# Gate projections of an attention stage with the gate weights held in TensorE and the activations streamed, and one engine for a rounding step

## The chip, the core and the metric

The kernel runs on one core of one Trainium2 chip. The metric is device time in microseconds (us): the median of several executions. The core has a matrix engine (TensorE, PE in the profile; PEld is its weight load, LDWEIGHTS), VectorE (DVE), ScalarE (ACT), GpSimd (POOL) and SyncE (SP), which here only issues DMAs. Each engine runs its own queue in order and waits on semaphores. Matmul results go to PSUM (8 banks); everything else lies in SBUF, most of it in one tensor named `arena`, at offsets written out by hand.

## What is computed

Sixteen batches of 256 tokens with 256 features (4 heads of 64). First an mLSTM-like cross attention whose queries are the normalised x and whose keys and values are the context, then a feed-forward block with simulated quantisation:

```
x = x + attention(layernorm(x), ctx, ctx, gate kernels, biases, scale)
x = x + ffn(layernorm(x), w_gate, w_up, w_down)

# in attention
g  = concat([q, k, v]) @ gate_kernel + bias          # input and forget gates, 4 heads each
qk = einsum('bhsd,bhtd->bhst', qh, kh) / sqrt(64)    # scores
# log_sigmoid and cumsum of the forget gates, running maximum, decay D, (qk * D) @ v, normalised

# in ffn
up = act_qdq(x @ dq(w_up).T);  gate = act_qdq(x @ dq(w_gate).T)
gate = act_qdq(gate * fixed_qdq_u16(sigmoid(gate)))
o = act_qdq(gate * up)                               # act_qdq rounds to 16-bit integers of a scale
return o @ dq(w_down).T                              # taken from the maximum of the whole tensor
```

Each `act_qdq` needs a maximum over the whole tensor before anything can be rounded.

## The kernel before

The order of each engine's work is written out by hand, engine by engine; semaphores are counters, and the buffers are few. The stages that matter here:

**Stage 1 (first 77 us): gates and scores.** For each batch n:

- DVE takes the layernorm statistics (`stats`, `stats_join`), POOL the inverse root (`rstd1`), and DVE writes the normalised query into one of two buffers `q_nat` (`norm_q`, L1078). It waits for `q_trans`, so that it can be two batches ahead of PE's transposes at most. From batch step 5 on, `step_with_weights` puts one of 12 parts of the dequantisation of the feed-forward weights (L1105, L1100, L1111, L1113, L1116) between these. Step b holds `norm_q(b - 1)`, and the last step is b = 16.
- PE transposes the query (`transposes`, L857, 4 blocks, ready when `q_ready` says so), and ACT copies it from PSUM to one of two buffers `q_t` (`evac_query`, L635).
- PE computes the gates (L874). Context and query are the held operand, 128 tokens at a time, and the 12 columns of `gate_w_mat` (4 input gates, 4 forget gates, and 4 columns that average the head's values) are streamed: 2 halves x 4 pieces of the contraction = 8 matmuls of 12 columns. ACT copies 24 columns out (`evac_gates`, L642).
- PE computes the scores (L886), 8 matmuls with a contraction of 64 each, four of them 256 and four 128 columns wide; neighbouring ones use the lower and the upper 64 rows of the array. ACT copies them out (`evac_scores`, L649).

PE's order is transposes(n+1), gates(n), scores(n). A matmul on float32 operands leaves two LDWEIGHTS and two MATMUL records in the trace (a transpose leaves one of each).

**Between stages 1 and 2.** When all gates are there (`gates_evac`), DVE adds the bias (L1145); log-sigmoid, cumulative sum, transposition and running maximum follow (`run_max`, `m_scan`). SP stores `run_max` (L428), and loads it back spread over partitions (L436, `load_max`), two batches ahead. POOL masks it (L539), ACT takes the exponentials (L697), DVE multiplies by the scores (L1220). Meanwhile PE transposes the weights (L911), ACT scales them (L666), and DVE splits them in two float16 parts (L1138, L1140). The first four context loads for the values (`load_v`, L420) stand in SP's queue right behind the loads of stage 1, ahead of the store of `run_max`.

**Combine stage (391.1 to 447.4 us).** Eight chunks k of 3 pairs j of tiles, 128 x 1024 elements each. The gate is rounded (times `INV_GS`), the up value is rounded (`quant_up`, L782, on ACT), their product is taken in integers, and its absolute maximum goes to `omax`. The work is split so: ACT rounds the gate of pairs 1 and 2 (L809) and of pair 0 in the last two chunks (`ACT_GATES`, L811); DVE rounds the gate of pair 0 otherwise (L1470). DVE multiplies pair 0 (L1478), POOL pairs 1 and 2 (L617). DVE takes all maxima (L1464). After the last, PE and DVE spread the maximum over all partitions, and the down projection (L1016) starts.

## Time and profile before

| | us |
|---|---|
| median of 3 runs (523.19 to 539.71) | 523.77 |
| profiled execution | 523.52 |
| its span, first to last instruction | 521.8 |
| PE busy, share | 374.7, 72% |
| DVE busy, share | 403.4, 77% |
| ACT busy, share | 298.9, 57% |
| POOL busy, share | 236.9, 45% |

No engine is busy all the time: the kernel is a row of stages separated by maxima over everything, and each stage has a bound of its own. So the shares say little, and the stretches of the trace have to be read one by one. Times below are us from the start of the span; durations of a group are means in ns where the column says so. "Idle" before an instruction names what ended the wait.

### The profile page before, as it was taken

The page shows a single profiled execution, that of the slowest core. Times are in us where ns is not written, and L with a number is a line of the kernel's source. Part 1 is how long each engine was busy: PE and PEld are TensorE (multiplying, and loading weights), DVE is VectorE, ACT ScalarE, POOL GpSimd, SP SyncE. Part 2 cuts the span into 40 slices and gives each one's busy share as a digit, 9 for nine tenths or more (in the row PEclk, how much of TensorE's full clock was granted, in tenths as well). Part 3 has the DMA queues.
Part 4 walks back from the last instruction along what each step waited for, and adds up shares of the span by engine and source line. Part 5 has one row for each costly group of instructions (what it writes and reads, how often), then busy time and mean ns, then how long its engine had stood idle before and what let it go on. Part 6 is the DMA issues. An engine that isn't in the chain of part 4 may idle for free.

```text
span 521.8 us, 7658 instructions
## 1 busy us (share of the span) xinstructions
PE 374.7 (72%) x2228; PEld 274.8 (53%) x2228; DVE 403.4 (77%) x735; ACT 298.9 (57%) x434; POOL 236.9 (45%) x192
## 2 busy tenths in 40 slices
PE   0999995787787878528999999999500000399997
PEld 0999983787686767413444443333200000288886
DVE  3499718689999999973656549999999999856561
ACT  1356567665656465343554469999939990443320
POOL 2233202389899999620000007777759995000000
PEclk9999998555555555556999999999955555599999
DMA  7980002245452351100000002430323300224241
GB/s 269 403 249 1 0 1 87 82 120 162 126 157 102 100 157 44 41 40 1 0 0 0 0 1 121 196 166 1 133 108 121 121 0 0 80 82 144 99 161 80
DMA packets 27655, 49.00 MB, mean 94 GB/s; under 512 B 17968, under 2 KB 19696, under 8 KB 26096
## 3 DMA queue, kind: packets, MB, share of 16 engines
q1 hardware_dynamic: 27632, 48.73, 27.1%
q8 instruction: 10, 0.16, 0.1%
q14 instruction: 13, 0.11, 0.1%
HBM read 33.98 MB, written 14.75 MB: 93 GB/s over the span
## 4 chain that ended last, share of the span: by engine, by line
PE 41%; DVE 35%; issue 9%; POOL 6%; ACT 5%; DMA 2%; DVEq 1%; SPq 0%; POOLq 0%; ACTq 0%
PE psum L983 14%; PE psum L1016 13%; PE psum L874 6%; PE psum L886 5%; POOL head_gain L558 5%; DVE umax L1378 4%; DVE omax L1464 3%; DVE gsmax L1403 3%; DVE arena L1220 3%; DVE arena L1478 3%; DVE arena L1470 2%; DVE floor_n L1209 2%; PE psum L857 2%; DVE wg_area L1408 2%; DVE sumsq L1225 2%
## 5 line engine op out<-in xcount | busy, mean ns | idle before, releaser
L604 POOL TENSOR_TENSOR arena<-arena,wg_area 128x1024 int32 x24 | 56.8, 2365 | 101.2 <-DVE wg_area L1408 101.2
L947 PE MATMUL psum<-arena 128*128 128x66 f32 x256 | 68.9, 424 | 24.9 <-POOL arena L531 19.1
L947 PEld LDWEIGHTS psum<-arena 128*128 128x128 f32 x256 | 61.7, 331 | 30.2 <-issue 27.0
L983 PE MATMUL psum<-arena,wu_parts 128*128 (+1 forms) x288 | 66.1, 380 | 4.1 <-ACT arena L779 3.5
L1016 PE MATMUL psum<-wd_parts,arena 128*128 128x256 f16 x576 | 65.5, 279 | 4.5 <-DVE arena L1521 4.5
L983 PE MATMUL psum<-arena,wg_area 128*128 (+1 forms) x288 | 65.0, 390 | 3.3 <-DVE arena L1363 3.3
L1016 PEld LDWEIGHTS psum<-wd_parts,arena 128*128 128x128 f16 x576 | 57.5, 100 | 12.5 <-issue 4.7
L848 PE MATMUL psum<-ident,red 128*128 128x128 f32 x6 | 2.5, 410 | 76.0 <-DVE red L1341 59.5
L1371 DVE TENSOR_REDUCE gmax<-arena (+1 forms) x24 | 29.3, 1220 | 28.3 <-ACT arena L766 28.3
L983 PEld LDWEIGHTS psum<-arena,wg_area 128*128 128x128 f16 x288 | 28.7, 100 | 39.4 <-issue 7.2
L983 PEld LDWEIGHTS psum<-arena,wu_parts 128*128 128x128 f16 x288 | 27.0, 97 | 42.7 <-ACT arena L779 9.0
L836 ACT ACTIVATE arena<-arena,sc 128x1536 int16<-128x1536 int32 x15 | 22.9, 1570 | 45.2 <-DVE arena L1521 27.6
L617 POOL TENSOR_TENSOR arena<-arena 128x1024 int32<-128x1024 int32 (+1 forms) x16 | 44.9, 2846 | 5.0 <-ACT arena L809 5.0
L766 ACT ACTIVATE arena<-psum 128x1024 f32 (+1 forms) x24 | 24.6, 1024 | 34.0 <-PE psum L983 34.0
L848 PEld LDWEIGHTS psum<-ident,red 128*128 128x128 f32 x6 | 1.0, 166 | 78.0 <-issue 63.8
L725 ACT ACTIVATE arena<-arena,shift,rstd 128x256 f32<-128x256 f32 (+1 forms) x32 | 17.5, 594 | 42.1 <-DVE shift L1268 42.1
L950 PE MATMUL psum<-arena 128*128 128x66 f32 x128 | 40.6, 421 | 0.0
L1530 DVE SCALAR_TENSOR_TENSOR arena<-psum,sc,arena 128x256 f32<-128x256 f32 x32 | 15.4, 482 | 28.9 <-PE psum L1016 28.3
L539 POOL TENSOR_SCALAR_AFFINE_SELECT arena<-arena 128x512 f32<-128x512 f32 x16 | 21.6, 1351 | 34.7 <-DMA arena<-running_max 34.7
L697 ACT ACTIVATE arena<-arena,a_nat 128x256 f32<-128x256 f32 x64 | 27.3, 498 | 14.4 <-POOL arena L541 9.4
L950 PEld LDWEIGHTS psum<-arena 128*128 128x128 f32 x128 | 35.0, 333 | 0.0
L649 ACT ACTIVATE arena<-psum 128x1024 f32 (+3 forms) x32 | 24.2, 807 | 14.2 <-PE psum L886 14.2
(148 smaller groups left out, 884.6 us busy)
## 6 DMA issues: line engine op xcount, KB each, us to landing
arena<-running_max SPq DMA_DIRECT2D x16, 512.0 KB, 3.8
up_spill<-arena SPq DMA_DIRECT2D x4, 1536.0 KB, 5.1
arena<-up_spill SPq DMA_DIRECT2D x4, 1536.0 KB, 6.7
arena<-x SPq DMA_DIRECT2D x8, 512.0 KB, 6.7
arena<-ctx_t SPq DMA_DIRECT2D x4, 1024.0 KB, 7.8
arena<-ctx_nat SPq DMA_DIRECT2D x16, 256.0 KB, 5.2
x_spill<-arena SPq DMA_DIRECT2D x8, 512.0 KB, 2.7
arena<-x_spill SPq DMA_DIRECT2D x8, 512.0 KB, 4.1
```

What stands on the lines that cost most here:

```text
L558: pool.tensor_tensor(head_gain[:, s, :], head_var[:, s, :], minus_half[:, :], ALU.pow).then_inc(gain_ready, 1)
L604: pool.tensor_tensor(int_pair(c, j), int_pair(c, j), sigq[j], ALU.mult).then_inc(gs_ready, 1)
L617: pool.tensor_tensor(int_pair(up_slot, j), int_pair(gate_slot, j), int_pair(up_slot, j), ALU.mult).then_inc(o_rest, 1)
L697: last = act.activation(decay[s][:, place(h) * SEQ:(place(h) + 1) * SEQ], max_bc[s][:, h, :], ACT.Exp, bias=a_col(0, n, h), scale=-1.0)
L766: act.activation(slot_pair(slot, j), bank_pair[j], ACT.Copy).then_inc(evac_sem, 1)
L874: last = pe.matmul(o, src[:, k, t], gate_w_mat[:, i * KT + k, :], start=(i == 0 and k == 0), stop=(i == 1 and k == KT - 1))
L886: last = pe.matmul(bank[3 + 2 * key_half + odd][:, hp * width:(hp + 1) * width], ct[r:r + DH, hp, key_half * P:(key_half + 1) * P], qt[r:r ...
L947: last = pe.matmul(o, decay[s][:, place(h) * SEQ + half * P:place(h) * SEQ + (half + 1) * P], v_aug[v // PAIR][:, v % PAIR, 0, h, :], star ...
L950: last = pe.matmul(o, decay[s][:, NH * SEQ + place(h) * P:NH * SEQ + (place(h) + 1) * P], v_aug[v // PAIR][:, v % PAIR, 1, h, :], start=Fa ...
L983: last = pe.matmul(bank[ft][:, :], parts[:, wp, k, ft * P:(ft + 1) * P], chunk_xq(c, xp, k), start=(n == 0 and k == 0), stop=(n == 2 and k ...
L1016: last = pe.matmul(bank[t][:, 0:HID], o_parts[v][:, o:o + P], wd_parts[:, wp, k, :], start=(q == 0 and k == 0), stop=(q == 2 and k == FT - 1))
L1371: dve.tensor_reduce(dst, slot_pair(slot_of(c), j), AX.X, ALU.max, apply_absolute_value=True).then_inc(done, 1)
```

## The change

**Gates.** The gate weights become the held operand, padded from 12 to 32 columns (`GPAD`), and context and queries are streamed, 256 tokens at a time. Four batches are done together (`batch_gates`, 16 matmuls with 256 columns): batch u of the group writes PSUM partitions 32u to 32u+31, that is, each batch has its own group of 32 columns of the array. The result is transposed (gate by token), so ACT copies it to SBUF (`evac_gates_t`), PE turns it with two transposes (`turn_gates`), and ACT copies it to `gates` (`evac_gates`), once per four batches. `q_t` has five buffers instead of two. These lie where the value buffers `v_aug` are later, so `load_v` on SP and the `memset` of the ones column on POOL now wait for the last gates and the last scores.

**Combine.** ACT rounds the gates of all 24 tiles; DVE's L1470 is gone. The very last product (chunk 7, pair 2) moves from POOL to DVE.

```diff
+            def batch_gates(g):
+                pe.wait_ge(ctx_loaded[g], 16)
+                pe.wait_ge(qt_ready, (g + 1) * UNROLL)
+                if g >= 2:
+                    pe.wait_ge(gates_t_ready, g - 1)
+                for i in range(2):
+                    for k in range(KT):
+                        for u in range(UNROLL):
+                            n = g * UNROLL + u
+                            src = (ctx_of(n), q_t[n % Q_RING])[i]
+                            last = pe.matmul(bank[2][u * GPAD:(u + 1) * GPAD, (g % 2) * SEQ:(g % 2 + 1) * SEQ],
+                                             gate_w_mat[:, i * KT + k, :], src[:, k, :],
                                              start=(i == 0 and k == 0), stop=(i == 1 and k == KT - 1))
                 last.then_inc(gates_done, 1)
...
+            def turn_gates(g):
+                pe.wait_ge(gates_t_ready, g + 1)
+                if g >= 1:
+                    pe.wait_ge(gates_evac, g)
+                for half in range(HALVES):
+                    last = pe.transpose(bank[7][:, half * P:(half + 1) * P], gates_t[g % 2][:, half * P:(half + 1) * P], ident[:, :])
+                last.then_inc(gates_nat, 1)
...
-            for b in range(BATCH + 2):
-                step1(b, b % UNROLL)
+            for n in range(BATCH):
+                if n == BATCH - 1:
+                    batch_gates(GROUPS - 1)
+                    turn_gates(GROUPS - 1)
+                scores(n)
+                if n < BATCH - 1 and n % UNROLL == UNROLL - 1:
+                    batch_gates(n // UNROLL)
+                elif n > 0 and n % UNROLL == 0:
+                    turn_gates(n // UNROLL - 1)
+                if n + 2 < BATCH:
+                    transposes(n + 2, n % 2)
...
+            for b in range(1, BATCH + 1):
+                evac_query(b - 1)
+                if b >= 2:
+                    evac_scores(b - 2)
+                    if (b - 2) % UNROLL == UNROLL - 1:
+                        evac_gates_t((b - 2) // UNROLL)
+                    elif (b - 2) % UNROLL == 0 and b > 2:
+                        evac_gates((b - 2) // UNROLL - 1)
+            evac_gates_t(GROUPS - 1)
+            evac_gates(GROUPS - 1)
...
+            sp.wait_ge(gates_evac, GROUPS)
+            sp.wait_ge(scores_ready, 2 * BATCH)
             for p in range(2):
                 load_v(p, p)
...
             def quant(k, gate_slot, up_slot):
                 for j in range(FP):
                     g = int_pair(gate_slot, j)
-                    if j > 0:
-                        act.activation(g, g, ACT.Copy, scale=col(INV_GS)).then_inc(gsq_rest, 1)
-                    elif isinstance(k, int) and k >= ACT_GATES:
-                        act.activation(g, g, ACT.Copy, scale=col(INV_GS)).then_inc(gsq_first_act, 1)
+                    act.activation(g, g, ACT.Copy, scale=col(INV_GS)).then_inc(gsq_ready, 1)
                     if up_slot is not None:
                         quant_up(up_slot, j)
...
             def combine(k, gate_slot, up_slot, last_slot):
-
-                g, o = int_pair(gate_slot, 0), int_pair(up_slot, 0)
-                if not isinstance(k, int) or k < ACT_GATES:
-                    dve.tensor_scalar(g, g, col(INV_GS), None, ALU.mult).then_inc(gsq_first, 1)
                 if last_slot is not None:
                     max_o(k - 1, 1, last_slot)
...
+                product(k, 0, gate_slot, up_slot)
                 if last_slot is not None:
                     max_o(k - 1, 2, last_slot)
                 max_o(k, 0, up_slot)
...
-            for j in (1, 2):
-                max_o(CHUNKS - 1, j, O_SLOTS[CHUNKS - 1])
+            product(CHUNKS - 1, FP - 1, CHUNKS - 5, O_SLOTS[CHUNKS - 1])
+            max_o(CHUNKS - 1, FP - 1, O_SLOTS[CHUNKS - 1])
+            max_o(CHUNKS - 1, 1, O_SLOTS[CHUNKS - 1])
```

PE's queue for one batch of stage 1 before (L857 the transposes, L874 the gates, L886 the scores):

```order
L857 MATMUL psum<-ident,arena 128x128 [waits q_ready]
L857 MATMUL psum<-ident,arena 128x128 x3
L874 MATMUL psum<-gate_w_mat,arena 128x12 [waits qt_ready,gates_evac]
L874 MATMUL psum<-gate_w_mat,arena 128x12 x7
L886 MATMUL psum<-arena 128x256 [waits scores_evac]
L886 MATMUL psum<-arena 128x256 x3
L886 MATMUL psum<-arena 128x128 [waits scores_evac]
L886 MATMUL psum<-arena 128x128 x3
```

PE's queue at the end of stage 1 after the change (L908 the scores of batches 14 and 15, L884 `batch_gates`, L894 `turn_gates`, L861 the spread of the weights' maximum):

```order
L870 MATMUL psum<-ident,arena 128x128 [waits q_ready]
L870 MATMUL psum<-ident,arena 128x128 x3
L908 MATMUL psum<-arena 128x256 [waits scores_evac,qt_ready,ctx_loaded3]
L908 MATMUL psum<-arena 128x256 x3
L908 MATMUL psum<-arena 128x128 [waits scores_evac]
L908 MATMUL psum<-arena 128x128 x3
L884 MATMUL psum<-arena 32x256 [waits gates_t_ready,qt_ready,ctx_loaded3]
L884 MATMUL psum<-arena 32x256 x15
L894 MATMUL psum<-ident,arena 128x128 [waits gates_evac,gates_t_ready]
L894 MATMUL psum<-ident,arena 128x128
L908 MATMUL psum<-arena 128x256 [waits scores_evac,qt_ready,ctx_loaded3]
L908 MATMUL psum<-arena 128x256 x3
```

The eight gate matmuls of each batch are gone, sixteen wider ones stand once per four batches, and the last group's gates and their turning stand ahead of the last scores.

DVE's queue at the end of the combine stage before (L1464 a maximum, L1478 a product) and after (L1493 a maximum, L1499 a product):

```order
L1464 TENSOR_REDUCE omax<-arena 128x1 [waits o_rest]
L1478 TENSOR_TENSOR arena<-arena 128x1024 [waits uq_ready,gsq_first_act]
L1464 TENSOR_REDUCE omax<-arena 128x1 [waits o_rest]
L1464 TENSOR_REDUCE omax<-arena 128x1 [waits o_first]
L1464 TENSOR_REDUCE omax<-arena 128x1 [waits o_rest] x2
```

```order
L1493 TENSOR_REDUCE omax<-arena 128x1 [waits o_rest]
L1499 TENSOR_TENSOR arena<-arena 128x1024 [waits uq_ready,gsq_ready]
L1493 TENSOR_REDUCE omax<-arena 128x1 [waits o_rest]
L1493 TENSOR_REDUCE omax<-arena 128x1 [waits o_first]
L1499 TENSOR_TENSOR arena<-arena 128x1024 [waits uq_ready,gsq_ready]
L1493 TENSOR_REDUCE omax<-arena 128x1 [waits o_first]
L1493 TENSOR_REDUCE omax<-arena 128x1 [waits o_rest]
```

One more product stands behind the last chunk's first maximum; its own maximum comes next, and POOL's last one at the end.

## Rows read from the trace of the kernel before

**Rows 1.** The page's slices, 13 us each: busy tenths, and PE's granted clock.
```profile
PE   0999995787787878528999999999500000399997
PEclk9999998555555555556999999999955555599999
```
**Rows 2.** Chain that ended last: start us, us, what, one batch of stage 1.
```profile
43.78 1.69 PE psum L874 x16
45.47 1.51 PE psum L886 x16
47.56 1.69 PE psum L874 x16
```
**Rows 3.** Stretches: PE, PEld, DVE, ACT, POOL busy, granted clock, DMA share, GB/s.
```profile
24.00:64.00 40.00, 40.00 (x384) 37.54 (x381) 37.14 (x125) 23.81 (x43) 14.71 (x24) 1.00 0.32 104
```
**Rows 4.** Timeline of DVE in stage 1 (start us, us, engine line op).
```profile
24.84 0.73 DVE L1078 TENSOR_SCALAR arena<-arena,mean_var,rstd 128x256 f32<-128x256 f32 x2
...
32.40 0.55 DVE L1105 TENSOR_REDUCE arena<-arena  x1
...
35.74 0.55 DVE L1105 TENSOR_REDUCE arena<-arena  x1
...
60.15 0.55 DVE L1105 TENSOR_REDUCE arena<-arena 128x12 f32<-128x384 f32 x1
...
62.81 0.74 DVE L1078 TENSOR_SCALAR arena<-arena,mean_var,rstd 128x256 f32<-128x256 f32 x2 [1.05 <-PE psum L857]
...
75.61 0.29 DVE L1145 TENSOR_TENSOR arena<-gates,gate_bias 128x128 f32<-128x128 f32 x1 [11.26 <-ACT gates L642]
```
**Rows 5.** Timeline of PE in narrow windows, one batch's first scores.
```profile
38.15 0.60 PE L886 MATMUL psum<-arena 64*128 64x256 f32 x4
38.37 0.60 PE L886 MATMUL psum<-arena 64*128 64x256 f32 x4
```
**Rows 6.** Timeline of PE, start of stage 1.
```profile
17.18 2.93 PE L886 MATMUL psum<-arena 64*128 64x256 f32 x16
20.04 1.03 PE L857 MATMUL psum<-ident,arena 128*128 128x128 f32 x4
```
**Rows 7.** Timeline of ACT in stage 1.
```profile
29.22 0.60 ACT L635 ACTIVATE arena<-psum 128x512 f32<-128x512 f32 x1
...
31.60 1.51 ACT L649 ACTIVATE arena<-psum 128x1024 f32 x2 [0.88 <-PE psum L886]
```
**Rows 8.** Timelines of SP, of POOL and of ACT, between stages 1 and 2.
```profile
26.12 8.52 SPq L420 DMA_DIRECT2D arena<-ctx_nat  x4
81.80 0.55 SPq L428 DMA_DIRECT2D running_max<-run_max  x1
...
119.69 1.43 SPq L420 DMA_DIRECT2D arena<-ctx_nat  x2
...
88.79 0.81 POOL L541 TENSOR_SCALAR_AFFINE_SELECT arena<-arena 128x512 f32<-128x512 f32 x1
...
90.24 0.69 ACT L666 ACTIVATE arena<-psum,sc 128x512 f32<-128x512 f32 x1 [1.13 <-DVE wd_parts L1140]
```
**Rows 9.** Timelines of ACT, of POOL and of DVE in the combine stage.
```profile
391.13 2.18 ACT L809 ACTIVATE arena<-arena,sc 128x1024 int32<-128x1024 int32 x2
...
430.65 1.15 ACT L782 ACTIVATE arena<-arena,sc 128x1024 int32<-128x1024 f32 x1
...
392.34 44.94 POOL L617 TENSOR_TENSOR arena<-arena 128x1024 int32<-128x1024 int32 x16 [4.97 <-ACT arena L809]
...
418.19 2.90 DVE L1470 TENSOR_SCALAR arena<-arena,sc 128x1024 int32<-128x1024 int32 x1
...
422.14 2.25 DVE L1478 TENSOR_TENSOR arena<-arena 128x1024 int32<-128x1024 int32 x1
...
441.67 1.21 DVE L1478 TENSOR_TENSOR arena<-arena 128x1024 int32<-128x1024 int32 x1
442.80 4.59 DVE L1464 TENSOR_REDUCE omax<-arena 128x1 f32<-128x1024 int32 x4
```

More of the change, by code:

```diff
@@ L43 @@
 GC = 3 * NH
+GPAD = 32
+GROUPS = BATCH // UNROLL
+Q_RING = UNROLL + 1
 SCORES = NH * (SEQ + P)
@@ L50 @@
 FP = FT // 2
-ACT_GATES = CHUNKS - 2
 BLOCK = 32
@@ L137, in bass_xattn_ffn @@
         q_nat = [at(A_TMP + i * 512, 512) for i in range(2)]
-        q_t = [at(A_TMP + 1024 + i * 512, 512).rearrange("p (k t) -> p k t", k=KT) for i in range(2)]
+        q_t = [at(A_TMP + 1024 + i * 512, 512).rearrange("p (k t) -> p k t", k=KT) for i in range(Q_RING)]
+        gates_t = [at(A_TMP + 3584 + i * SEQ, SEQ) for i in range(2)]
+        gate_w_mat = at(A_TMP + 4096, 2 * KT * GPAD).rearrange("p (k g) -> p k g", g=GPAD)
         w_int = at(A_TMP + 5376, W_PART // 2).bitcast(I16)
@@ L211, in bass_xattn_ffn @@
         gates_done = sem("gates_done")
+        gates_t_ready = sem("gates_t_ready")
+        gates_nat = sem("gates_nat")
         gates_evac = sem("gates_evac")
@@ L519, in _ @@
             over_batches(pool, lambda b, u: lagging(rstd1, 0, b, u))
+            pool.wait_ge(gates_evac, GROUPS)
+            pool.wait_ge(scores_ready, 2 * BATCH)
             for i in range(2):
@@ L608, in _, with combine_rest @@
                     gated(c, j)
-            def combine_rest(k, gate_slot, up_slot):
-                for j in range(1, FP):
-                    pool.wait_ge(gsq_rest, k * (FP - 1) + j)
-                    apart(pool, k * (FP - 1) + j)
+            def combine_rest(k, gate_slot, up_slot, pairs=range(1, FP)):
+                for j in pairs:
+                    pool.wait_ge(gsq_ready, k * FP + (j + 1))
+                    apart(pool, k * FP + (j + 1))
                     pool.wait_ge(uq_ready, k * FP + (j + 1))
@@ L647, in evac_scores @@
                     act.wait_ge(scores_ready, n * 2 + (key_half + 1))
-                    apart(act, n * 2 + (key_half + 1))
+                    if n == BATCH - 2 and key_half == 1:
+                        act.wait_ge(gates_done, GROUPS)
                     act.activation(scores_of(n, key_half * NH * SEQ, 2 * width).rearrange("p (i n) -> p i n", i=2),
@@ L859, in transposes, with scores @@
                 last.then_inc(q_trans, 1)
-            def gates_and_scores(n, v):
-                ct, qt = ctx_of(n), q_t[v % 2]
-                if due(n):
-                    pe.wait_ge(gates_evac, n)
-                if v == 0:
-                    pe.wait_ge(ctx_loaded[n // UNROLL], 16)
-                pe.wait_ge(qt_ready, n + 1)
-                for half in range(HALVES):
-                    t = slice(half * P, (half + 1) * P)
-                    o = bank[2][:, half * GC:(half + 1) * GC]
-                    for i, src in enumerate((ct, qt)):
-                        for k in range(KT):
-                            last = pe.matmul(o, src[:, k, t], gate_w_mat[:, i * KT + k, :],
+            def batch_gates(g):
+                pe.wait_ge(ctx_loaded[g], 16)
+                pe.wait_ge(qt_ready, (g + 1) * UNROLL)
+                if g >= 2:
+                    pe.wait_ge(gates_t_ready, g - 1)
[6 more added lines that the diff above has]
+                                             gate_w_mat[:, i * KT + k, :], src[:, k, :],
                                              start=(i == 0 and k == 0), stop=(i == 1 and k == KT - 1))
                 last.then_inc(gates_done, 1)
+            def turn_gates(g):
[5 more added lines that the diff above has]
+                last.then_inc(gates_nat, 1)
+            def scores(n):
+                ct, qt = ctx_of(n), q_t[n % Q_RING]
+                pe.wait_ge(ctx_loaded[n // UNROLL], 16)
+                pe.wait_ge(qt_ready, n + 1)
                 for key_half in range(HALVES):
@@ L889, in gates_and_scores @@
                     last.then_inc(scores_ready, 1)
-            def step1(b, u):
-                lagging_from(2, transposes, 1, b, u)
-                lagging(gates_and_scores, 2, b, u)
             transposes(0, 0)
@@ L1459, in max_o @@
                     dve.wait_ge(o_first, k + 1)
+                elif isinstance(k, int) and k == CHUNKS - 1 and j == FP - 1:
+                    dve.wait_ge(o_first, CHUNKS + 1)
                 else:
```

59 lines of the change are left out of this document (26 added, 33 removed).

## The prediction

> **What bounds the kernel now.** I read the page's slices first [rows 1]: PE is busy nine tenths from the second slice to the sixth (stage 1, 13 to 77 us), then less, and is idle for four slices around 391 to 447 us (the combine stage). These are the two stretches that the change touches, and each has its own bound.
>
> Stage 1, by the chain of waits: from 20 us on it runs on PE alone. One batch costs 47.56 - 43.78 = 3.785 us [rows 2]: gates 1.69, scores 1.51, and 0.585 left for the transposes. But the stretches show DVE nearly as full, 37.14 of 40 us [rows 3]. Where DVE does not wait for PE, one of its steps (a batch and a twelfth of the weights) takes 35.74 - 32.40 = 3.34 us [rows 4]. Only its last steps wait: the query of batch 15 was written at 62.81 after 1.05 us of waiting for PE [rows 4]. So PE is the bound by only 0.44 us a batch, and DVE is next. The stage ends where DVE adds the bias to the last gates, at 75.61 [rows 4]; everything up to the attention stage hangs on that.
>
> Combine stage: DVE works from 391.1 to 442.80 + 4.59 = 447.4 without a gap, and POOL's 16 products stand back to back, 44.94 / 16 = 2.81 us each [rows 9]. DVE's rounding takes 2.90 us there and its product 2.25, while a product with POOL idle takes 1.21 [rows 9]. So the two engines hold each other up, and DVE's rounding is on the chain. ACT is done at 430.65 + 1.04 = 431.7, 15.7 us before the stage's end.
>
> **Stage 1, part by part.** Removed from PE: the gates, 1.69 us in each of 16 batches [rows 2]. Added: per four batches 16 matmuls on float32, thus 32 records of 256 columns, and two transposes. What a record costs is seen at the scores: records of 256 columns start 38.37 - 38.15 = 0.216 us apart, and they start in twos, one for each half of the rows [rows 5]. So 0.216 us is the price of a 256-column record, or of as many as run side by side. No row of before shows column groups. Bounds for one group of four batches: all four side by side, 8 x 0.216 = 1.73 us; two side by side (the second record of one batch beside the first of the next), 3.46; one at a time, 6.91, about the 4 x 1.69 = 6.76 that go. I take 1.73, with the rows on the row halves as nearest: there the hardware starts two records of different halves together though each half's two records follow one another in the program.
>
> The Trainium skill, TensorE: Matmul & The Clock Gate, part 3, speaks for both sides. It gives 2.38x for three column tiles (by which, as an estimate, a group would cost some 2.2 to 2.9 us), and it says that LDWEIGHTS overlaps with matmuls in flight only where the row group differs, which here it never does; by that, an estimate is the whole 6.9 us. No row of before decides between them; the second is a rival below.
>
> Moving the tile shape costs PE some 0.1 us each time, and the two turning transposes about half of 0.585, so I put 0.45 us for `turn_gates` with its switch. PE then needs per four batches 4 x (1.51 + 0.585) + 1.83 + 0.45 = 10.7 us, against DVE's 4 x 3.34 = 13.4. DVE becomes the bound. ACT needs 0.60 + 1.51 us a batch [rows 7], plus two small copies per four batches (about 0.4 and 0.25, between the 128x512 copy's 0.60 and nothing), some 2.3 us a batch: hidden below 3.34.
>
> When does it end? DVE's step 8 starts at 32.40, step 16 would start at 32.40 + 8 x 3.34 = 59.12 instead of 60.15 [rows 4]. In that last step the query could be written after 62.81 - 1.05 - 60.15 = 1.61 us, thus at 60.73, and is ready at 61.45. Then, in PE's new order: transposes of batch 15 to 62.0, scores of batch 14 to 63.6, the last group's gates to 65.4. ACT has meanwhile copied the first half of these scores, but the second half waits for the gates (0.6 us, to 66.1, since its target overlies their context) and stands ahead of the gates' copy in ACT's queue (0.4, to 66.5). PE turns them (0.4, to 66.95), ACT copies (0.3), and DVE starts at 67.3. Saved: 75.61 - 67.3 = **8.3 us**. The last scores then end 1.2 us after DVE's start; before it was 75.35 + 1.51 - 75.61 = 1.25 us (one batch's scores behind its last gates) [rows 2, 4], so what follows keeps its distance.
>
> Late next could be the value loads. SP now issues four of them behind the last scores, 1.2 us after the bias, ahead of the store of `run_max`, which came 81.80 - 75.61 = 6.2 us after it [rows 8]. Two such issues took 1.43 us in the attention stage, the first four 8.52 in the crowd of loads of stage 1 [rows 8]. At the first price SP is free 4.1 us after the bias, in time. At the second the store is 1.2 + 8.5 - 6.2 = 3.5 us late; the slack is 90.93 - 89.6 = 1.3 us (POOL's mask is done at 89.6, ACT, which it feeds, only at 90.93 [rows 8]), so 2.2 us would be lost. There is no crowd of loads at that time; I take 0. POOL's two `memset`s wait likewise and have until the values are used; 0.
>
> **Combine stage, part by part.** DVE loses six roundings, and ACT gains six at 1.04 us. ACT does 39 roundings from 391.13 to 431.7 [rows 9], 1.04 us each without a gap; with 45 it ends at 437.9, and one chunk takes 6 x 1.04 = 6.24 us. DVE needs per chunk 3 maxima at 1.15 (4.59 / 4) and one product at 1.2 to 2.25, at most 5.7; POOL two products at 2.81 at most, 5.6 [rows 9]. Both stay below 6.24, so ACT paces the stage. Its end: both inputs of the last pair at 437.9; DVE is free by then or 0.4 later (its first product of chunk 7 may begin at 433.8 and be held up by POOL's, followed by two maxima). Then the moved product, 1.2 to 2.2, and two maxima, 2.3: 441.4 to 442.8. I take 442.1. Saved: 447.4 - 442.1 = **5.3 us**. All that follows (spreading, down projection) is as before.
>
> **Sum**: 523.5 (the profiled execution, 0.3 below the median) - 8.3 - 5.3 = **509.9 us**, with 0.1 for the longer `memset` of the weights and the like: **510 us**.
>
> **Rivals.**
> 1. *Two column groups at a time* (a batch's two records follow one another, and only neighbours in the program overlap). PE needs 12.4 us per four batches, still below 13.4, so it shows only in the last group: 1.7 us more. 511.7 us. For it: the second record of a batch has to wait for the first anyway.
> 2. *Column groups run one after another.* PE needs 4 x 2.095 + 7.0 + 0.45 = 15.8 us per four batches, above 13.4, and stays the bound. From the transposes of batch 4 (the query is ready at 25.57 [rows 4], so 26.1) come 12 scores (18.1), 11 transposes (6.4), 4 groups (28.0), 3 turnings (1.35), then 1.8 for the last turning: 81.8, 6.2 later than before; 523.5 + 6.2 - 5.3 = 524.4 us. It decides once a group costs more than 13.4 - 8.4 - 0.45 = 4.6 us. For it: no row shows column groups together. Against: the row halves do run together.
> 3. *The granted clock falls to 1.2 GHz in stage 1*: this one is slower than before. Clock now: 9 or more in the slices of stage 1, that is 2.4 GHz, and about 5, 1.2 GHz, all through the attention stage, though PE is busy 7 to 8 tenths there [rows 1]. The first scores, at 17.18, took 2.93 us instead of 1.5, and the transposes behind them 1.03 [rows 6], so PE began at the lower level whatever the slice says. The new PE waits for DVE in every batch, and once for 3 to 4 us (between batches 3 and 4, when DVE waits for the weights' load). At 1.2 GHz all along: 12 x 2.9 + 11 x 0.9 + 4 x 3.5 + 3 x 0.8 + 2.2 = 63.3, from 26.1 to 89.4, 13.8 later; 523.5 + 13.8 - 5.3 = 532.0 us. Against it: per batch the array still gets the scores and the transposes, within 3.34 us instead of 3.785, and gates of 256 columns instead of 12, so it streams more columns per us than before, when the clock held; and at the lower level PE would have no gaps, which is how it rose at the start. It costs something only where PE needs over 3.34 us for long; a short fall is made good behind DVE, which may be two batches ahead.
> 4. *The value loads hold up the store* (above): 512.1 us.
>
> **How the numbers follow.** Forecast 0.55; rival 1 0.18; rival 2 0.13; rival 3 0.08; rival 4 0.06. A measurement of this kernel can tell about 2% from no change, 10.5 us, so faster by over 2% means below 513.3. The forecast, its two small rivals and their spread of 1.5 us lie there for the most part: faster 0.68. Within 2% lie rival 2, partial falls of the clock, and the upper edge: 0.27. Slower by over 2% (above 534) needs rival 3 with something more: 0.05. Range: from 507 (442.8 becomes 441.4, and DVE's steps lose their small waits) to 516, which takes in rivals 1 and 4 and a fall of the clock that costs a few us; beyond lie rivals 2 and 3, together 0.2.
>
> **What would show it.** Right: in the timeline the 32 gate records of a group within 1.7 to 2 us, starts in fours; PE idle behind `q_ready`, DVE steps of 3.34 us to the end; the bias at 67 to 68 us; the slice clock 9 in stage 1; the store of `run_max` 6.2 us behind it; in the combine stage ACT without a gap, 6.24 us a chunk, DVE and POOL waiting for ACT, the last maximum 50 to 51.5 us behind the first rounding instead of 56.2. Wrong: starts one by one 0.216 us apart and DVE waiting for PE's transposes (rival 2); transposes of over 0.9 us in stage 1 (rival 3); in the combine stage POOL still back to back, in which case ACT is not the pace and less than 5.3 us comes.

## The result, and the profile after

| | before | after |
|---|---|---|
| median, us | 523.48 (4 executions) | 508.89 (4 executions, 508.43 to 509.46) |
| profiled execution | 523.52 | 508.52 |
| its span | 521.8 | 506.8 |

The ratio is 0.9683, with a 95% interval of 0.9628 to 0.9738: 2.6 to 3.7% faster. Kernels with the old gate matmuls, the one before among them, have some executions that are 5 to 16 us longer (here one at 539.71, in `combine_only` two of four, in `before_early` four of eight), which none of the new ones has; the readings below compare the others, but a ratio can hold the shorter of them (that of `after_again` counts 528.89 and 529.13 for the kernel before). The medians differ by 14.6 us, the two profiled spans by 15.0. The forecast was 13.6 (510.0 us, range 507 to 516). By the medians the time lies in the range, with a quotient of 0.972; by the ratio it is 523.48 x 0.9683 = 506.9, just below its lower end. The traces account for 15.0 of the 16.6 us that the ratio gives.

Where the 15.0 us are, each point read in both traces:

| point | before | after | gained up to here |
|---|---|---|---|
| bias added to the gates (DVE) | 75.61 | 67.36 | 8.25 |
| first product of the attention stage (DVE) | 92.94 | 84.78 | 8.16 |
| first projection starts (PE) | 237.33 | 229.46 | 7.87 |
| first gate rounded in the combine stage (ACT, L809, now L824) | 391.13 | 382.62 | 8.51 |
| last maximum of the combine stage (DVE) | 447.42 | 433.41 | 14.01 |
| down projection starts (PE) | 452.64 | 438.62 | 14.02 |
| span | 521.8 | 506.8 | 15.0 |

Stage 1 brought 8.25, the combine stage 14.01 - 8.51 = 5.50. The rest comes in two places that the change does not touch, the two long runs of PE. They answer to no row of before that was shown, so both kernels' pieces stand here, from the chain that ended last (start us, us, what), before first:

```profile
237.33 67.56 PE psum L983 x300
452.64 65.54 PE psum L1016 x576
```
```profile
229.46 66.91 PE psum L1010 x300
438.62 64.56 PE psum L1043 x576
```

The same matmuls are 0.65 and 0.98 us shorter. The stretches tell why (us, busy of PE, PEld, DVE, ACT, POOL, granted clock, DMA share, GB/s), before first:

```profile
240.00:243.00 3.00, 3.00 (x9) 0.98 (x7) 0.00 (x0) 0.20 (x1) 0.00 (x0) 0.55 0.00 0
455.00:458.00 3.00, 3.00 (x17) 2.11 (x16) 2.13 (x3) 2.85 (x3) 0.00 (x0) 0.54 0.00 0
```
```profile
232.00:235.00 3.00, 3.00 (x12) 1.25 (x11) 0.08 (x1) 0.59 (x1) 0.00 (x0) 0.74 0.00 0
441.00:444.00 3.00, 3.00 (x26) 2.54 (x25) 2.10 (x3) 2.85 (x3) 0.00 (x0) 0.87 0.00 0
```

Both runs begin at a granted clock of 0.5 (1.2 GHz), and it rises to 1 (2.4 GHz) within these stretches. A mean of 0.55 over 240 to 243 means the last 0.1 x 3 us at full clock, so the rise lies at 242.7, 5.4 us behind PE's start; the others are 5.1, 4.1 and 3.1. So the clock rose 1.3 and 2.0 us sooner after the start than before, and at half speed half of that is lost: 0.65 and 1.0. That is the whole rest: 8.25 - 0.4 (small losses on the way through the attention stage, not followed up) + 5.50 + 0.65 + 0.98 = 15.0.

**Stage 1 after.** The page's slices, which answer to [rows 1]:

```profile
PE   0798875968878687438999999999600000499997
PEclk9989986555555555557999999999955555599999
```

The stretch that answers to [rows 3]:

```profile
24.00:64.00 40.00, 34.04 (x350) 25.58 (x354) 37.13 (x126) 25.88 (x41) 14.29 (x22) 0.96 0.19 77
```

PE is busy for 34.0 us of 40 instead of 40.0, DVE for 37.1 as before. PE's timeline (start us, us, engine line op out<-in xcount, idle before and what ended it) around one group of four batches and at the end of the stage; the gates L884 answer to L874 in [rows 2], the transposes L870 to L857:

```profile
38.80 0.66 PE L870 MATMUL psum<-ident,arena 128*128 128x128 f32 x4 [0.87 <-DVE arena L1105]
39.38 1.58 PE L908 MATMUL psum<-arena 64*128 64x256 f32 x16
40.89 1.93 PE L884 MATMUL psum<-arena 128*32 128x256 f32 x32
...
48.84 0.66 PE L870 MATMUL psum<-ident,arena 128*128 128x128 f32 x4 [1.19 <-DVE arena L1105]
...
63.61 1.93 PE L884 MATMUL psum<-arena 128*32 128x256 f32 x32
66.60 0.44 PE L894 MATMUL psum<-ident,arena 128*128 128x128 f32 x2 [1.05 <-ACT arena L648]
```

Four batches' gates take 1.93 us, and PE waits for DVE's normalised query. DVE has no wait between its steps, which are 3.35 us apart to the end; these rows of its timeline answer to [rows 4]:

```profile
55.86 0.54 DVE L1132 TENSOR_REDUCE arena<-arena  x1
...
59.21 0.55 DVE L1132 TENSOR_REDUCE arena<-arena 128x12 f32<-128x384 f32 x1
...
60.73 0.73 DVE L1105 TENSOR_SCALAR arena<-arena,mean_var,rstd 128x256 f32<-128x256 f32 x2
...
67.36 0.29 DVE L1172 TENSOR_TENSOR arena<-gates,gate_bias 128x128 f32<-128x128 f32 x1 [5.09 <-ACT gates L652]
```

SP behind stage 1 (answers to [rows 8]):

```profile
68.65 2.78 SPq L423 DMA_DIRECT2D arena<-ctx_nat  x4
73.53 0.55 SPq L433 DMA_DIRECT2D running_max<-run_max  x1
```

The four value loads cost SP 2.78 us, and the store of `run_max` comes 73.53 - 67.36 = 6.17 us behind the bias, as before (6.19).

**Combine stage after** (answers to [rows 9]), timelines of ACT (the first gates and the last up value), of POOL, and of DVE for the last chunk:

```profile
382.62 4.25 ACT L824 ACTIVATE arena<-arena,sc 128x1024 int32<-128x1024 int32 x4
...
428.35 1.14 ACT L798 ACTIVATE arena<-arena,sc 128x1024 int32<-128x1024 f32 x1
```
```profile
421.31 4.69 POOL L624 TENSOR_TENSOR arena<-arena 128x1024 int32<-128x1024 int32 x2 [1.56 <-ACT arena L798]
427.55 2.36 POOL L624 TENSOR_TENSOR arena<-arena 128x1024 int32<-128x1024 int32 x1 [1.55 <-ACT arena L798]
```
```profile
423.71 1.22 DVE L1493 TENSOR_REDUCE omax<-arena 128x1 f32<-128x1024 int32 x1 [0.62 <-POOL arena L624]
425.43 1.65 DVE L1499 TENSOR_TENSOR arena<-arena 128x1024 int32<-128x1024 int32 x1 [0.50 <-ACT arena L798]
...
429.59 1.40 DVE L1499 TENSOR_TENSOR arena<-arena 128x1024 int32<-128x1024 int32 x1 [0.25 <-ACT arena L798]
431.03 2.34 DVE L1493 TENSOR_REDUCE omax<-arena 128x1 f32<-128x1024 int32 x2
```

ACT has no gap between its roundings, each 1.04 us behind the last. POOL now waits for it in every chunk, and DVE for it or for POOL.

Most of POOL's products now take 2.36 us. Before, 2.81 was only the mean. These are DVE's first rounding, made while POOL was idle, and three of POOL's products that follow one another beside the DVE rows of [rows 9] (timelines of before, in narrow windows):

```profile
391.18 0.75 DVE L1470 TENSOR_SCALAR arena<-arena,sc 128x1024 int32<-128x1024 int32 x1
```
```profile
418.18 2.36 POOL L617 TENSOR_TENSOR arena<-arena 128x1024 int32<-128x1024 int32 x1
420.50 2.81 POOL L617 TENSOR_TENSOR arena<-arena 128x1024 int32<-128x1024 int32 x1
423.26 3.35 POOL L617 TENSOR_TENSOR arena<-arena 128x1024 int32<-128x1024 int32 x1
```

The first of the three stands wholly beside DVE's rounding (418.19 to 421.09) and is not longer for it. It is the rounding that grows, from 0.75 to 2.90 us, and it ends 0.55 us behind POOL's product. DVE's product at 422.14 likewise ends 1.08 us behind POOL's second, and POOL's third, which starts 1.1 us ahead of the end of DVE's product, takes 1.0 longer. So a rounding or product of DVE and a product of POOL that meet run nearly one after the other, and the later one waits; DVE's maxima take 1.2 us whatever POOL does. This is why a rounding that alone costs DVE 0.75 us cost it 2.90 in four of its six.

### The profile page after: what moved, and what is told of

It is laid out like the page before. It is cut to its first block, busy times and chain, and to the rows that moved or that the text cites. A ratio compares the mean times of both kernels' runs of the same rounds, so it can differ in the third digit from the quotient of the medians.

```text
span 506.8 us, 7277 instructions
## 1 busy us (share of the span) xinstructions
PE 356.4 (70%) x2108; PEld 250.2 (49%) x2108; DVE 390.1 (77%) x730; ACT 305.2 (60%) x432; POOL 228.1 (45%) x191
## 4 chain that ended last, share of the span: by engine, by line
DVE 32%; PE 30%; ACT 14%; issue 11%; POOL 6%; DMA 4%; DVEq 1%; SPq 1%; ACTq 0%; POOLq 0%
PE psum L1010 14%; PE psum L1043 13%; POOL head_gain L565 5%; ACT arena L798 4%; ACT arena L824 4%; DVE umax L1405 4%; DVE gsmax L1430 3%; DVE arena L1247 3%; DMA arena<-w_down 2%; DVE floor_n L1236 2%; DVE wg_area L1435 2%; DVE sumsq L1252 2%; DMA arena<-x 2%; DVE xmax L1301 2%; ACT arena L803 1%
## 5 line engine op out<-in xcount | busy, mean ns | idle before, releaser
L861 PE MATMUL psum<-ident,red 128*128 128x128 f32 x6 | 2.5, 410 | 70.5 <-DVE red L1368 54.0
L624 POOL TENSOR_TENSOR arena<-arena 128x1024 int32<-128x1024 int32 (+1 forms) x15 | 35.6, 2389 | 15.5 <-ACT arena L798 9.4
L1557 DVE SCALAR_TENSOR_TENSOR arena<-psum,sc,arena 128x256 f32<-128x256 f32 x32 | 15.3, 482 | 27.9 <-PE psum L1043 27.3
L861 PEld LDWEIGHTS psum<-ident,red 128*128 128x128 f32 x6 | 1.0, 166 | 72.5 <-issue 58.3
L798 ACT ACTIVATE arena<-arena,sc 128x1024 int32<-128x1024 f32 (+1 forms) x24 | 27.2, 1139 | 8.3 <-DVE sc L1465 8.3
L1493 DVE TENSOR_REDUCE omax<-arena 128x1 f32<-128x1024 int32 (+1 forms) x24 | 28.4, 1210 | 4.3 <-POOL arena L624 4.2
```

The lines of the kernel that those rows point to most:

```text
L624: pool.tensor_tensor(int_pair(up_slot, j), int_pair(gate_slot, j), int_pair(up_slot, j), ALU.mult).then_inc(o_rest, 1)
L798: act.activation(int_pair(slot, j), slot_pair(slot, j), ACT.Copy, scale=col(INV_U)).then_inc(uq_ready, 1)
L1493: dve.tensor_reduce(dst, int_pair(slot, j), AX.X, ALU.max, apply_absolute_value=True).then_inc(omax_done, 1)
```

## Experiments

The theory: in stage 1 the four column groups run side by side, so PE falls below DVE, and DVE's 3.35 us a step set the end; in the combine stage ACT's 1.04 us a rounding do; what is left of the difference hangs on the moment at which the granted clock rises. The main rivals: the groups do not overlap and the gain has another source; PE is still the bound; the moved product, not ACT, gave the gain in the combine stage; the shorter projections are the change's own doing.

**The same kernel again** (no edit).

> The changed kernel once more, for its ratio. Theory A: its parts save 8.2 us (stage 1) and 5.5 us (combine), 13.7 together, and what came beyond that in the first profile (about 1.6 us) is the moment at which the granted clock rises behind the start of the two projections, which differs from execution to execution: 508.4 to 510.5 us, ratio 0.971 to 0.975, and in its profile the span equals 521.8 - 13.7 minus half of the time by which the two rises come earlier than in the profile of before (there 5.4 and 5.1 us behind PE's start). Theory B: the change itself shortens the projections: they last 66.9 and 64.6 us again whatever the clock row says.

Measured: 509.17 us (507.98 to 509.63), ratio 0.9685 (0.9607 to 0.9763). In its trace the first projection took 66.51 us with the clock's rise 3.27 us behind its start, the down projection 64.36 with 2.69. The kernel and its matmuls are the same as in the first trace (66.91 and 64.56, 4.08 and 3.14), so the length goes with the rise and not with the change. The span of 506.3 us is 0.5 above what theory A gives (508.1 - 2.3 = 505.8): the loads that DVE waits for landed 0.5 later (its first weight step at 23.26), and the bias came at 67.86.

**Each part alone.** `gates_only` is the changed stage 1 with the combine stage of before, `combine_only` the other way round (the hunks of the diff, taken or left).

> The changed stage 1 with the combine stage of before. Theory A (the two parts are independent, stages in a row): 523.5 - 8.2 = 515.3 us, 514 to 516.5 with the clock's rise; first bias addition at 67.4 us of the span; combine stage 56.2 us long as before. Theory B (the parts help each other): clearly more or less than 8.2.

> The kernel before with only the combine stage changed. Theory A: 523.5 - 5.5 = 518.0 us, 517 to 519.3; from the end of the scale computation to the last maximum 50.9 us instead of 56.3; ACT 1.04 us a rounding without a gap, 45 of them. Theory B: the gain of the combine stage depends on stage 1: another number.

Measured: 514.55 us (ratio 0.9783, 0.9705 to 0.9861), bias at 67.51; and 517.04 and 517.44 us, bias at 75.44. From ACT's first gate rounding to the last maximum the stage takes 439.78 - 383.46 = 56.3 us with the old combine code and 441.64 - 390.84 = 50.8 with the new. Each part brings its own gain alone: 523.5 - 514.55 = 9.0 and 523.5 - 517.2 = 6.3. They are somewhat over 8.3 and 5.3 in both, and their sum is 15.3 against 14.6 together. The traces, free of the clock's part, give 75.61 - 67.51 = 8.1 and 56.3 - 50.8 = 5.5: nothing is given back, and nothing beyond the two and the clock is needed.

The two long pieces of PE in five kernels with the same matmuls, against the time from PE's start to the rise of the clock:

| kernel | first projection: rise after, length | down projection: rise after, length |
|---|---|---|
| after, again | 3.27, 66.51 | 2.69, 64.36 |
| after | 4.08, 66.91 | 3.14, 64.56 |
| `combine_only` | 5.19, 67.46 | 3.63, 64.81 |
| before | 5.40, 67.56 | 5.13, 65.54 |
| `gates_only` | 5.82, 67.77 | 5.30, 65.62 |

Every row fits half the delay plus a constant (64.87 and 63.0) within 0.03 us. So the mechanism of this term is shown. What sets the delay is not: `last_on_pool` below has 66.50 and 65.97 (6.0 us) with stage 1 and the projections of after.

**How the column groups run.** Three kernels change where the 16 matmuls of a group of batches write, or in what order they stand. The first two also close each matmul by itself (`start` and `stop`) and clear the bank at the start of the kernel, so they leave out the sums and, where batches share a column group, the gates of all but the last of them.

`one_group`:

```diff
-                            last = pe.matmul(bank[2][u * GPAD:(u + 1) * GPAD, (g % 2) * SEQ:(g % 2 + 1) * SEQ],
+                            last = pe.matmul(bank[2][0:GPAD, (g % 2) * SEQ:(g % 2 + 1) * SEQ],
                                              gate_w_mat[:, i * KT + k, :], src[:, k, :],
-                                             start=(i == 0 and k == 0), stop=(i == 1 and k == KT - 1))
+                                             start=True, stop=True)
```

> The changed kernel with the gate matmuls of all four batches in the same column group (partitions 0 to 31 of PSUM, each matmul closed by itself, so their sums and 12 of 16 batches' gates are left out; the other partitions are zeroed at the start). Theory A (the hardware runs different column groups side by side, one column group in turn): 32 records take 32 x 0.216 = 6.9 us instead of 1.93; PE becomes the bound, the bias comes at about 82 us instead of 67.4, total about 508.9 + 14.5 = 523 us. Rival (a record's price has nothing to do with the column group, it is the short weight load that makes them quick): 1.9 us a group and 509 us.

`two_groups`:

```diff
-                            last = pe.matmul(bank[2][u * GPAD:(u + 1) * GPAD, (g % 2) * SEQ:(g % 2 + 1) * SEQ],
+                            last = pe.matmul(bank[2][(u % 2) * GPAD:(u % 2 + 1) * GPAD, (g % 2) * SEQ:(g % 2 + 1) * SEQ],
...
-                                             start=(i == 0 and k == 0), stop=(i == 1 and k == KT - 1))
+                                             start=True, stop=True)
```

> The same with two column groups in turn (batches 0 and 2 of the four in one, 1 and 3 in the other). Theory A: 3.46 us for 32 records (starts in twos, 0.216 us apart), PE still has slack behind DVE (12.4 of 13.4 us per four batches), only the last group shows: bias 1.7 us later, 510.6 us. Theory that PE is near its bound already: several us more.

Timelines of PE. After, a window 0.1 us wide at the start of a group: four records have started in it.

```profile
40.89 0.42 PE L884 MATMUL psum<-arena 128*32 128x256 f32 x4
```

`two_groups`, the same window (two records), and its last two groups whole, with the turning that stands behind the last:

```profile
42.72 0.41 PE L884 MATMUL psum<-arena 128*32 128x256 f32 x2
```
```profile
55.42 3.65 PE L884 MATMUL psum<-arena 128*32 128x256 f32 x32
...
65.79 3.65 PE L884 MATMUL psum<-arena 128*32 128x256 f32 x32
70.47 0.44 PE L894 MATMUL psum<-ident,arena 128*128 128x128 f32 x2 [1.03 <-ACT arena L648]
```

`one_group`, the window (one record) and the whole:

```profile
46.54 0.40 PE L884 MATMUL psum<-arena 128*32 128x256 f32 x1
```
```profile
46.54 7.09 PE L884 MATMUL psum<-arena 128*32 128x256 f32 x32
```

So 32 records take 7.09, 3.65 and 1.93 us in one, two and four column groups: 32, 16 and 8 starts, 0.216 us apart, plus 0.2 us at the end. Four groups are 7.09 / 1.93 = 3.7 times as fast as one. The step from one group to two is made with the same `start` and `stop`, so these are not the cause. `one_group` ran in 527.49 us (ratio 1.0068, 1.0045 to 1.0091), bias at 85.37: with one column group the gain of stage 1 is gone and more. The mechanism was expected so, but it came out 3.4 and 4.5 us later than the expected 82 and 523. Part of that is the clock: behind PE's wait before batch 4 the scores took 2.93 us, and the first group's gates 7.78.

`two_groups` is the **miss**: 512.96 us (ratio 0.9783, 0.9755 to 0.9812) and bias at 71.22, 3.9 us later than after where 1.7 was expected. In it PE does not wait for DVE once in the rows read between 28 and 66 us. Its gates start at 29.69, 42.72, 55.42 and 65.79, thus 12.70 us for four batches, and without its 3.65 of gates that leaves 9.05 for scores, transposes, turning and switches. In it stand two waits of 0.17 us for ACT's copies of the query. PE's need with 1.93 is therefore 11.0, and 12.7 with two groups, below DVE's 4 x 3.35 = 13.4 but only by 0.7. PE begins this race late: between batches 3 and 4 it waits while DVE waits for the weights' load, and what follows runs at 1.2 GHz. In after:

```profile
25.68 1.11 PE L870 MATMUL psum<-ident,arena 128*128 128x128 f32 x4 [3.56 <-DVE arena L1105]
```

With 2.4 us of slack a group PE catches up; with 0.7 it has not by the last group, which starts 65.79 - 63.61 = 2.2 us late and takes 1.7 longer: the 3.9.

`gates_twice`:

> The changed kernel doing the gate matmuls of the first three groups twice (same result), 1.9 us more PE work in each. Theory A (DVE is the bound of stage 1, PE has 13.4 - 10.7 = 2.7 us to spare in four batches): bias within 0.3 us of 67.4, 509 us. Rival (PE is still the bound): 5.6 us later, 514.5 us.

The gates of the first three groups of batches are computed twice:

```diff
-                for i in range(2):
+                for again in range(2 if g < GROUPS - 1 else 1):
+                    for i in range(2):
...
```

Measured: 509.64 us (508.85 to 510.44), bias at 68.84. PE has 3 x 1.73 = 5.2 us more to do, and the end moves by 1.5. DVE hides 3.7 of them, so PE isn't the bound in after. But the expected 0.3 was wrong for the same reason as above: a double group costs 3.66 us, about what `two_groups` pays, and the last group starts at 65.09, 1.5 us late. Of the 2.2 us by which it is late in `two_groups`, 0.7 are therefore that trace's own: there PE's wait before batch 4 was 4.4 us instead of 3.6, and the first group of gates still began at the low clock (3.97 us instead of 3.65).

**Order of issue.** The same 16 matmuls to the same four column groups, but all 4 of a batch before the next batch:

```diff
-                for i in range(2):
-                    for k in range(KT):
-                        for u in range(UNROLL):
+                for u in range(UNROLL):
+                    for i in range(2):
+                        for k in range(KT):
```

> The changed kernel with the loops of the gate matmuls turned inside out: the eight records of one batch stand together, then those of the next, same work and result. Theory A1 (records start in program order, so that only neighbours overlap): about 29 of 32 slots are left, 6.3 us a group, PE-bound, about 520 us. Theory A2 (each column group works down its own records as far as PE's queue reaches): still about 2 us a group and 509 us. In the order of the changed kernel both give nearly full overlap only if a batch's second record does not hold up the next batch's first.

```profile
43.51 4.59 PE L884 MATMUL psum<-arena 128*32 128x256 f32 x32
```

Measured: 516.75 us (516.5 to 517.0, ratio 0.9856, 0.9827 to 0.9884), bias at 74.84. Neither of the two expectations was right: not side by side as in after (1.93), not one by one (7.09). The first four records start alone, the next 24 in twos, the last four alone again: 20 starts, 0.216 us apart. Starts strictly in the order of the program, each record behind the one before it in its column group, would need 29. So some records start ahead of earlier ones: by the counts, each batch begins when four of the eight records of the batch before have started. That a record which must wait for its own column group lets only few behind it go ahead is my reading; no run varies the depth. Either way the gain rests on the innermost loop over the batches: with it 508.9, without it 516.75. At 9.05 + 4.59 = 13.6 us per four batches PE is again above DVE's 13.4, where the prediction had put the point of decision (4.6 us a group).

**Is DVE the bound?** In both kernels DVE's first weight step waits for the loads of all weights. This edit lets the first three steps wait for `w_gate` alone, in the changed kernel (`early_weights`) and in the one before (`before_early`):

```diff
-            dve.wait_ge(w_loaded, 48)
+            dve.wait_ge(wg_loaded, 16)
             for b in range(W_LAG, 2 * UNROLL):
                 step_with_weights(b, b % UNROLL)
+            dve.wait_ge(w_loaded, 32)
...
```

(SP's load of `w_gate` counts on `wg_loaded` in it.)

> The changed kernel, with DVE waiting for w_gate alone before its first three weight steps (parts 0 to 2 lie in w_gate) and for the other two loads only ahead of the fourth. Theory A (DVE is the bound of the new stage 1, and its 6.3 us of waiting for w_down, from 16.4 to 22.8 us, is on the chain): each DVE step comes up to 6.3 us earlier, bias at about 61 to 62 us, 508.9 - 6 = 502.9 us, 502 to 504.5. Rival: PE or the loads of x and ctx bound the first steps, then it is 1 to 4 us only; rival that PE is still the bound: nothing.

> The kernel before with DVE waiting for w_gate alone before its first three weight steps, the edit that took 6.4 us from the changed kernel. Theory A (PE is the bound of stage 1 before, DVE has slack): bias still at 75.6 us, PE's 3.785 us a batch unchanged, 523.5 us, within 1 us. Rival (DVE and PE share the bound before): 1 us or more earlier.

DVE's first weight step in after and in `early_weights` (timelines of DVE):

```profile
22.77 0.55 DVE L1132 TENSOR_REDUCE arena<-arena 128x12 f32<-128x384 f32 x1 [6.34 <-DMA arena<-w_down]
```
```profile
16.41 0.55 DVE L1133 TENSOR_REDUCE arena<-arena 128x12 f32<-128x384 f32 x1
...
60.99 0.29 DVE L1174 TENSOR_TENSOR arena<-gates,gate_bias 128x128 f32<-128x128 f32 x1 [5.09 <-ACT gates L653]
```

The step starts 6.36 us earlier and the stage ends 6.37 us earlier: all of it is passed on, as only the bound of a stage does. The time is 502.56 us (501.49 to 503.16, ratio 0.9552, 0.9474 to 0.963). The granted clock no longer falls in stage 1 either (1.00 over 24 to 64 us). In the kernel before the same edit brings nothing: 523.4 to 525.5 us, ratio 1.0007 (0.9987 to 1.0026). DVE there starts early too, and then waits for PE:

```profile
21.46 0.74 DVE L1079 TENSOR_SCALAR arena<-arena,mean_var,rstd 128x256 f32<-128x256 f32 x2 [2.79 <-PE psum L858]
...
28.59 0.73 DVE L1079 TENSOR_SCALAR arena<-arena,mean_var,rstd 128x256 f32<-128x256 f32 x2 [3.82 <-PE psum L858]
```

In that execution (525.45 us, the longest of the four) the clock had also not yet risen there: the transposes at 27.37 took 1.11 us, and the bias came at 79.51, 3.9 us later than expected. Its two long runs of PE, at 66.28 and 64.88 us, gave 1.9 of that back. The other three (523.38 to 524.34 us) came out level with before; they have no trace. The pair shows the change of bound from PE to DVE without any sum.

**Is ACT the bound of the combine stage?** Two edits: the very last product back to POOL, and, separately, the first of the 45 roundings (24 gates and 21 up values behind 382.6 us) from ACT to DVE, which has nothing to do there.

`last_on_pool`:

```diff
-            combine_rest(CHUNKS - 1, CHUNKS - 5, O_SLOTS[CHUNKS - 1], range(1, FP - 1))
+            combine_rest(CHUNKS - 1, CHUNKS - 5, O_SLOTS[CHUNKS - 1])
...
-            product(CHUNKS - 1, FP - 1, CHUNKS - 5, O_SLOTS[CHUNKS - 1])
-            max_o(CHUNKS - 1, FP - 1, O_SLOTS[CHUNKS - 1])
-            max_o(CHUNKS - 1, 1, O_SLOTS[CHUNKS - 1])
+            for j in (1, 2):
+                max_o(CHUNKS - 1, j, O_SLOTS[CHUNKS - 1])
```

> The changed kernel with the very last product (chunk 7, pair 2) back on POOL. Both of its inputs are there at the end of ACT's last rounding, POOL then needs 2.35 us where DVE takes 1.4, but DVE can take the maximum of pair 1 meanwhile. Theory A (the move is worth little, the gain is ACT's and DVE's share of the roundings): the last maximum 0.1 to 0.5 us later, 509 us. Theory B (the move carries a good part of the 5.5 us): 1.5 us or more later.

`first_on_dve`, in `product` (ACT leaves that gate out):

```diff
+                if isinstance(k, int) and k == 0:
+                    g = int_pair(gate_slot, j)
+                    dve.tensor_scalar(g, g, col(INV_GS), None, ALU.mult).then_inc(gs0_ready, 1)
...
```

> The changed kernel with DVE, which waits there, rounding the gate of chunk 0, pair 0; ACT has one rounding less (44). Theory A (ACT's row of roundings at 1.04 us is the bound of the new combine stage): the stage ends 1.0 us earlier, 508 us. Theory B (DVE or POOL are the bound as before): nothing or later.

Measured from ACT's first gate rounding to the last maximum: 50.79 us in after; 432.73 - 381.84 = 50.89 in `last_on_pool` (509.49 us, 509.25 to 509.73); 432.03 - 382.27 = 49.76 in `first_on_dve` (507.96 us, 507.48 to 508.44; ratio 0.9702, 0.9662 to 0.9742). Taking one rounding of 1.04 us from ACT shortens the stage by 1.03; the moved product is worth 0.1. ACT is the bound, and all but 0.1 us of the gain comes from DVE's lost roundings. In `first_on_dve` two of POOL's products that start during a product of DVE take 3.07 and 3.16 us, so the two engines still meet there, without a cost to the stage.

**Both savings at once.** `early_weights` and `first_on_dve` together:

> The changed kernel with both, the early weight steps and the first rounding on DVE. Theory A (independent stages, each at its bound): 502.6 - 1.0 = 501.6 us, 500.5 to 502.8.

Measured: 501.97 us (501.43 to 502.61), ratio 0.9584 (0.9556 to 0.9612); bias at 60.98, combine stage 426.49 - 376.73 = 49.76. Both savings are kept in the trace. The medians differ by 0.6 us only; between the two profiled executions it is the clock that takes the rest, with 67.86 against 66.36 us in the first projection and 65.54 against 65.95 in the down projection.

## Why the prediction came out as it did

- **PE was the bound of stage 1 by 0.44 us a batch, and DVE is next.** Right: `early_weights` is worth 6.4 us after the change and nothing before it.
- **A group of four batches' gates takes 1.73 us.** Right. The row is 1.93 us long with the last records' 0.2 us, but the next matmul starts 1.87 us behind the first (40.89 to 42.76), where 1.83 was put down with the switch. PE's need per four batches is 11.0, not 10.7; what the sum left out are mainly the two waits of 0.17 us for ACT's copies. Neither matters behind DVE's 13.4. The Trainium skill, TensorE: Matmul & The Clock Gate, part 3, had been weighed against the row: its 2.38x for three column tiles is 0.79 a tile, where the trace shows 3.7x for four groups, 0.92 a group. Its rule that LDWEIGHTS overlaps with matmuls in flight only where the row group differs does not hold here: all 32 records use the same rows, the first four matmuls start between 40.89 and 40.92, and PEld makes eight loads between 40.89 and 41.05, the last four of them while these matmuls run. The nearest row of the trace was the better guide.
- **Bias at 67.3, 8.3 us saved.** Right: 67.36 and 8.25. Of its steps, the query at 60.73 is met to the hundredth by luck (DVE's step 16 began at 59.21, 0.09 later than worked out, and the query came 0.09 sooner in it); the gates' end at 65.4 (now 63.61 + 1.93 = 65.5) and the turning at 66.5 (now 66.60) are met within 0.1.
- **Value loads at 0.** Right: 2.78 us for four, at 0.7 each nearly the lower of the two prices, and the store kept its 6.2 us.
- **Combine stage 5.3 us, ACT the pace, end at 442.1.** Right: 5.5. The end would have been 391.1 + 50.8 = 441.9. But "two products at 2.81 at most" took a mean for a maximum: before, POOL's products took 2.3 to 3.4 us, and two at 3.35 would have been above ACT's 6.24 us a chunk. They weren't, since most no longer meet a step of DVE at their start.
- **Rival 1 at +1.7 us.** Wrong when it was built: +3.9. The failed step is "it shows only in the last group", which took PE's mean need of 12.4 us to be enough. The need is 12.7, the slack 0.7 and not 1.0, and PE starts the stage's second part behind, after 4.4 us of waiting and a stretch at 1.2 GHz. A mean below the bound does not clear a backlog in three groups. About 0.7 of the 3.9 us is the later rise of the clock in that one trace.
- **Rival 2 at 524.4 us.** Built, it came to 527.5; a group costs 7.09 us rather than 6.91 to 7.0, and at the low clock the first took longer still (7.78). It is no rival to the result, since the groups do run together.
- **Rival 3, the clock.** In stage 1 it fell in one place only, as the prediction allowed: behind PE's wait before batch 4, where transposes took 1.11 us instead of 0.66, and it was back by the first group's gates at 29.2. The later waits of up to 1.2 us did not bring it down.
- **The range, and the step that failed.** Its lower end of 507 took in the spread of the two stages only. The step that failed is "all that follows (spreading, down projection) is as before", with "so what follows keeps its distance" behind stage 1, which put the rest of the kernel at no change and no spread: the two long runs of PE, at the start of which the clock has to rise, measured 0.65 + 0.98 = 1.63 us less than before. They vary by 1.6 us each (66.28 to 67.86, and 64.33 to 65.97) between traces of kernels with equal code there, so that this fell to the good is luck, and both came late in the trace of before from which the sum started. A lower end of about 505.5 would have held that. It is not the whole distance to 506.9: the medians give 14.6 us, the ratio 16.6, as if the kernel before took 525.5. No trace shows where these 2.0 us are, and their cause stays open.

## What to carry to other kernels

Small float32 matmuls that hold a narrow operand (32 columns) can share the array four at a time if the innermost loop changes the column group; written batch by batch they lose about half of what they save in PE's time (4.59 us against 1.93 and 7.09), and this stage lost nearly all of its gain (bias at 74.84, 75.61 before). When the bound of a stage is lightened by a lot and the next engine is some 10% behind, price the change by the next engine's step, and look for the wait at that engine's start, which cost nothing until then: here it was worth another 6.4 us. And a rival whose engine stays just under the bound needs its backlog followed through, not its mean.

## What the runs showed of the hardware

- Four column groups of one set of rows run side by side: 32 records of 128 x 32 held and 256 streamed float32 columns in 1.93 us, against 3.65 with two groups and 7.09 with one.
- The order of issue counts too: the same 32 records to the same four groups, batch by batch, take 4.59 us, in 20 starts where strict program order would need 29.
- The granted clock rises 2.7 to 6.0 us behind PE's start after an idle stretch, differently from trace to trace; half of that delay is the cost, 1.3 to 3.0 us each time it has to rise. What sets the moment was not found.
- A product of 128 x 1024 integers on POOL takes 2.36 us, also beside DVE's maxima, and up to 3.35 when it starts during a product of DVE. DVE's rounding takes 0.75 us with POOL idle and 2.90 when it starts with a product of POOL, DVE's product 1.23 and up to 2.29. What DVE's step loses is the wait for the end of POOL's.
